# Paged attention in a five-layer kernel: own keys weighed through zero-padded 128-row values, own columns of two heads turned together, normalisation moved to the output stage

**Profile.** One profiled execution on the slowest core, in us unless ns is written; L12 is line 12 of the kernel. 1 busy time (PEld: TensorE's weight loads), 2 busy tenths in 40 slices (PEclk: granted clock), 3 DMA queues, 4 the chain that ended last, 5 costly groups with the idle time before them and its releaser, 6 DMA issues. The chain is left out here.

```text
span 3095.4 us, 60250 instructions
## 1 busy us (share of the span) xinstructions
PE 2869.6 (93%) x16652; PEld 2328.8 (75%) x16652; DVE 1786.9 (58%) x4737; ACT 1411.7 (46%) x3919; POOL 811.7 (26%) x1072
## 2 busy tenths in 40 slices
PE   5858488999999969999999999999999999879999
PEld 4334326888888858888888888888888888768887
DVE  3642376878777126666666666666666666532222
ACT  2720395666566324555455555545554455321111
POOL 0100014666666112322232223222322232000000
PEclk8879798999999979999999999999999999989999
DMA  6322332323333254434444434443444344343332
GB/s 218 128 55 92 134 105 80 107 94 105 94 101 99 106 182 140 158 140 141 135 155 142 141 134 156 142 141 134 153 145 141 134 152 147 113 149 121 117 131 79
DMA packets 229582, 397.65 MB, mean 128 GB/s; under 512 B 23661, under 2 KB 114029, under 8 KB 229494
## 3 DMA queue, kind: packets, MB, share of 16 engines
q1 hardware_dynamic: 192630, 262.39, 25.1%
q0 software_dynamic: 36864, 134.23, 13.1%
HBM read 295.90 MB, written 100.66 MB: 128 GB/s over the span
## 5 line engine op out<-in xcount | busy, mean ns | idle before, releaser
L1283 ACT ACTIVATE at_probs<-at_scores,at_least 128x544 f32<-128x544 f32 x512 | 382.8, 748 | 761.5 <-DVE at_least L1224 666.3
L1149 PE MATMUL at_psS<-at_K,at_Q 128*128 128x256 f32 (+1 forms) x2048 | 608.8, 420 | 15.5 <-POOL at_K L1055 15.5
L1224 DVE CUSTOM_DVE_ANT_0 at_scores<-at_psS,at_mask 128x544 f32<-128x544 f32 x512 | 370.6, 724 | 187.5 <-PE at_psS L1149 183.4
L1149 PEld LDWEIGHTS at_psS<-at_K,at_Q 128*128 128x128 f32 x2048 | 348.5, 190 | 104.6 <-issue 15.7
L960 POOL TENSOR_TENSOR pr_m<-pr_u,crossed 128x256 f32<-128x256 f32 x320 | 356.1, 1133 | 211.6 <-DVE pr_u L913 211.6
L1173 PEld LDWEIGHTS at_psO<-at_PT,at_V 128*128 128x128 f32 x2048 | 308.8, 191 | 57.3 <-DMA at_V<-in_L_cond_v_cache,at_rows_slot 3.1
L812 PE MATMUL pr_ps<-pr_WH,XH 128*128 128x512 f32 x768 | 316.3, 412 | 0.0
L1173 PE MATMUL at_psO<-at_PT,at_V 128*128 128x128 f32 x2048 | 311.4, 275 | 2.7 <-DMA at_V<-in_L_cond_v_cache,at_rows_slot 2.2
L1179 PE MATMUL at_psO<-at_PT,at_V 128*128 128x128 f32 x2048 | 312.3, 275 | 0.0
L1160 PE MATMUL at_psP<-ident,at_probs 128*128 128x128 f32 x2048 | 309.4, 274 | 2.0 <-DVE at_probs L1248 1.5
L812 PE MATMUL pr_ps<-pr_WH,XL 128*128 128x512 f32 x768 | 303.3, 395 | 0.0
(11 more groups left out here) (155 smaller groups left out, 4648.2 us busy)
## 6 DMA issues: line engine op xcount, KB each, us to landing
qT<-pr_turned_out SPq DMA_DIRECT2D x128, 256.0 KB, 2.3
at_Q<-qT SPq DMA_DIRECT2D x64, 512.0 KB, 3.3
oT<-at_out SPq DMA_DIRECT2D x64, 512.0 KB, 5.4
ol_o<-oT SPq DMA_DIRECT2D x32, 1024.0 KB, 6.8
l0w_nat<-in_L_cond_weight SPq DMA_DIRECT2D x16, 1024.0 KB, 5.4
x<-l_y_row SPq DMA_DIRECT2D x48, 256.0 KB, 2.0
l_x_row<-x SPq DMA_DIRECT2D x32, 256.0 KB, 2.7
l2w_nat<-in_L_cond_weight SPq DMA_DIRECT2D x8, 1024.0 KB, 6.6
```

Of the source, the lines that this page charges most:

```text
L1149: last = nc.tensor.matmul(part.rearrange("p (n k) -> p n k", k=PSIZE), Q[:, s, h, :], K[:, s, pages, h, :], start=True, stop=True)
L1224: nc.vector.tensor_tensor_reduce(out=scores[:, h % 2, :], in0=psS[:, h % 2, FROM:FROM + KEYS], in1=mask[:, s, :], scale=-SCALE, scalar=-MA ...
L1283: nc.scalar.activation(probs[:, h % 2, :], scores[:, h % 2, :], ACT.Exp, bias=least[:, h % 2:h % 2 + 1], scale=-1.0, accum_out=total[:, h ...
```

**Timings so far.**

- time, median of 3 runs: 3102.7 us (3102.53 to 3103.99)
- span of the profiled execution: 3095.4 us
- TensorE busy (matmul) over the span: 2869.6 us, 93%
- VectorE, ScalarE, GpSimd busy: 58%, 46%, 26%
- mean granted TensorE clock: 0.964
- first attention scores to last own product (from windows): about 1155 to 2690 us
- TensorE, VectorE, ScalarE busy from 1600 to 2000 us, granted clock: 399.85, 269.69, 201.88 of 400 us, 1.00
- output products: from 2741 us to the end, TensorE busy 280.00 of 280 us from 2800 to 3080 us
- load of half a tile of the output layer (1 MB), issue to landing: 6.8 us median
- subtraction over half a tile on VectorE (128x2048), mean: 2.29 us
- DMA busy share from 2800 to 3080 us: 0.33

**Computes.**

```python
# layer 3, B = 64 batches, S = 32 own tokens, 32 query heads, 8 key heads of D = 128, L = 512 cached keys
q = rope(rmsnorm(x @ Wq.T)); k = rope(rmsnorm(x @ Wk.T)); v = x @ Wv.T
kc = k_cache[block_table].reshape(bsz, L, HK, D)      # 16 pages of 32 keys for each batch
vc = v_cache[block_table].reshape(bsz, L, HK, D)
k_all = concatenate([kc, k], axis=1); v_all = concatenate([vc, v], axis=1)
scores = einsum('bqhd,bkhd->bhqk', q, k_all) * SCALE
scores = where(valid, scores, -1e30)                  # cached keys beyond the batch's length; own keys are valid
probs = softmax(scores, axis=-1)
o = einsum('bhqk,bkhd->bqhd', probs, v_all)
return o.reshape(bsz, seqlen, HQ * D) @ Wo.T          # added to x
```

**Modification.**

- The own keys of a batch are loaded both ahead of the cached pages and behind them. Even heads take the order cached, own; odd heads own, cached. The probabilities of a whole batch lie side by side, so that own columns of heads 2p and 2p+1 are adjacent (64 columns), with 32 cached columns on either side.
- One transpose of 128 columns turns the own columns of both heads. The own values stand in a tile of 128 rows per head that is zero outside the head's 32 rows, so each head's own product runs over 128 rows.
- The value products of four heads gather in one PSUM bank, and one copy takes four heads out of it.
- TensorE's order in a step becomes: scores of h+2, all of the cached product of h, after odd h the own products of two heads, the transposes of h+1, after even h the own transpose of the pair.
- The probabilities aren't normalised in attention. The sums are kept, turned and inverted once at its end and stored; the output layer loads the inverses broadcast to all partitions and multiplies its input by them before splitting it.

Long runs of removed lines, which stand in the listing above, are left out of the diff.

```diff
-        K = c.sb("at_K", [P, 2, NPP + 1, HK, PSIZE])
-        V = c.sb("at_V", [P, 2, CH + 1, HK * DH])
+        K = c.sb("at_K", [P, 2, NPP + 2, HK, PSIZE])
+        V = c.sb("at_V", [P, 2, CH, HK * DH])
+        V_own = c.sb("at_V_own", [P, 2, HK, DH])
...
-        mask = c.sb("at_mask", [P, 2, KEYS])
-        scores, probs = c.sb("at_scores", [P, 2, KEYS]), c.sb("at_probs", [P, 2, KEYS])
+        mask = c.sb("at_mask", [P, 2, S + L + S])
+        scores, probs = c.sb("at_scores", [P, 2, KEYS]), c.sb("at_probs", [P, HK * KEYS])
         least = c.sb("at_least", [P, 2])
-        total, inverse = c.sb("at_total", [P, 2]), c.sb("at_inverse", [P, 2])
-        PT = c.sb("at_PT", [P, 2, CH + 1, P])
+        sums, totals = c.sb("at_sums", [P, 2, HK]), c.sb("at_totals", [P, UNITS])
+        totals_inv = c.sb("at_totals_inv", [P, UNITS // P, P])
+        PT, PT_own = c.sb("at_PT", [P, 2, CH, P]), c.sb("at_PT_own", [P, 2, P])
         psS = c.ps("at_psS", [P, 2, 2 * BANK])
-        psP, psX, psO = c.ps("at_psP", [P, CH, P]), c.ps("at_psX", [P, BANK]), c.ps("at_psO", [P, 2, BANK])
+        psP, psX, psO = c.ps("at_psP", [P, CH, P]), c.ps("at_psX", [P, BANK]), c.ps("at_psO", [P, 2, QUAD, P])
...
-                sp.dma_start(K[:, s, NPP, :, :].rearrange("d h k -> d (h k)").rearrange("d (c m) -> d c m", c=2),
-                             kT_own[b]).then_inc(k_loaded[s], 16)
+                for n in (0, NPP + 1):
+                    sp.dma_start(K[:, s, n, :, :].rearrange("d h k -> d (h k)").rearrange("d (c m) -> d c m", c=2),
+                                 kT_own[b]).then_inc(k_loaded[s], 16)
             def load_own_values(b, s):
-                sp.dma_start(V[0:S, s, CH, :], v_own[b]).then_inc(v_own_loaded[s], 16)
+                by_place = v_own[b].rearrange("s (p j d) -> s j p d", p=PAIRS, j=2)
+                for j in range(2):
+                    sp.dma_start(V_own[j * S:(j + 1) * S, s, j::2, :], by_place[:, j, :, :]).then_inc(
+                        v_own_loaded[s], 16)
...
+                    sp.wait_ge(closed, b * PAIRS + PAIRS)
                     load_own_values(b + 2, s)
...
         @block.gpsimd
         def _(pool):
+            nc.gpsimd.memset(V_own[:], 0.0).then_inc(v_own_zeroed, 1)
             nc.gpsimd.iota(keyi[:], pattern=[[1, L]], base=0, channel_multiplier=0).then_inc(counted, 1)
             for j in range(BPT):
...
                 unit = b * HK + h
                 if h == 0:
-                    wait_loads(pe, k_loaded[s], b, s, 2)
+                    wait_loads(pe, k_loaded[s], b, s, 3)
                     for sem, pages in ((k_act, ACTS), (k_dve, DVES), (k_pool, POOLS)):
                         pe.wait_ge(sem, b * len(pages) + len(pages))
                 if not known(b) or unit >= 2:
                     pe.wait_ge(masked, unit - 1)
-                for start, pages in ((FROM, slice(0, LEFT)), (BANK, slice(LEFT, NPP + 1))):
+                first = 1 - h % 2
+                for start, pages in ((FROM, slice(first, first + LEFT)), (BANK, slice(first + LEFT, first + NPP + 1))):
                     part = psS[:, h % 2, start:start + (pages.stop - pages.start) * PSIZE]
                     last = nc.tensor.matmul(part.rearrange("p (n k) -> p n k", k=PSIZE), Q[:, s, h, :],
                                             K[:, s, pages, h, :], start=True, stop=True)
...
             def turn(b, h):
                 unit = b * HK + h
-                pe.wait_ge(normed, unit + 1)
+                pe.wait_ge(exped, unit + 1)
                 if not known(b) or unit >= 1:
                     pe.wait_ge(cached_kept, unit)
-                    pe.wait_ge(own_kept, unit)
+                start = h * KEYS + h % 2 * S
                 for n in range(CH):
...
+                    last = nc.tensor.transpose(psP[:, n, :], probs[:, start + n * P:start + (n + 1) * P], ident[:])
+                last.then_inc(turned, 1)
+            def turn_own(b, p):
+                pair, start = b * PAIRS + p, p * 2 * KEYS + L
+                if not known(b) or pair >= 1:
+                    pe.wait_ge(own_kept, pair)
+                nc.tensor.transpose(psX[:, 0:P], probs[:, start:start + P], ident[:]).then_inc(own_turned, 1)
+            def weigh(b, s, h):
+                unit, q = b * HK + h, h // QUAD
                 if h == 0:
                     wait_loads(pe, v_loaded[s], b, s, CH)
-                    wait_loads(pe, v_own_loaded[s], b, s, 1)
+                if h % QUAD == 0 and (not known(b) or b * 2 + q >= 2):
+                    pe.wait_ge(out_kept, b * 2 + q - 1)
                 pe.wait_ge(cached_kept, unit + 1)
...
+                for n in range(CH):
+                    last = nc.tensor.matmul(psO[:, q, h % QUAD, :], V[:, s, n, h * DH:(h + 1) * DH],
+                                            PT[:, h % 2, n, :], start=h % QUAD == 0 and n == 0, stop=False,
+                                            skip_group_check=True)
+                last.then_inc(weighted, 1)
+            def weigh_own(b, s, p):
+                if p == 0:
+                    wait_loads(pe, v_own_loaded[s], b, s, 2)
+                pe.wait_ge(own_kept, b * PAIRS + p + 1)
+                for h in (2 * p, 2 * p + 1):
+                    last = nc.tensor.matmul(psO[:, h // QUAD, h % QUAD, :], V_own[:, s, h, :], PT_own[:, p % 2, :],
+                                            start=False, stop=h % QUAD == QUAD - 1, skip_group_check=True)
+                last.then_inc(closed, 1)
             score(0, 0, 0)
             score(0, 0, 1)
...
                         score(*at(b, s, h + 2))
-                    weigh_start(b, s, h)
+                    weigh(b, s, h)
+                    if h % 2 == 1:
+                        weigh_own(b, s, h // 2)
                     if exists(b, h + 1):
-                        turn(b, h + 1)
-                    weigh_end(b, s, h)
+                        turn(b + (h + 1) // HK, (h + 1) % HK)
+                    if h % 2 == 0:
+                        turn_own(b, h // 2)
             batches(nc.tensor, body)
+            pe.wait_ge(sums_kept, B)
+            pe.wait_ge(cached_kept, UNITS)
+            for n in range(UNITS // P):
+                last = nc.tensor.transpose(psP[:, n, :], totals[:, n * P:(n + 1) * P], ident[:])
+            last.then_inc(sums_turned, 1)
         @block.vector
...
+                    nc.vector.tensor_scalar(mask[:, s, S:S + L], keyf[:], lensf[:, ds(b, 1)], MASKED, ALU.is_ge,
                                             ALU.mult).then_inc(mask_made, 1)
                     dve.wait_ge(mask_made, b + 1)
                 dve.wait_ge(scored, unit + 1)
+                if not known(b) or unit >= 2:
+                    dve.wait_ge(exped, unit - 1)
                 dve.sem_inc(scores_seen, 1)
+                first = (1 - h % 2) * S
                 nc.vector.tensor_tensor_reduce(out=scores[:, h % 2, :], in0=psS[:, h % 2, FROM:FROM + KEYS],
-                                               in1=mask[:, s, :], scale=-SCALE, scalar=-MASKED, op0=ALU.add,
+                                               in1=mask[:, s, first:first + KEYS], scale=-SCALE, scalar=-MASKED, op0=ALU.add,
                                                op1=ALU.min, accum_out=least[:, h % 2:h % 2 + 1]).then_inc(masked, 1)
...
+            def keep_own(b, p):
+                pair = b * PAIRS + p
+                dve.wait_ge(own_turned, pair + 1)
+                if not known(b) or pair >= 2:
+                    dve.wait_ge(closed, pair - 1)
+                nc.vector.tensor_copy(PT_own[:, p % 2, :], psX[:, 0:P]).then_inc(own_kept, 1)
+            def keep_out(b, s, q):
+                dve.wait_ge(closed, b * PAIRS + q * 2 + 2)
+                if q == 0 and (not known(b) or b >= 2):
                     dve.wait_ge(stored[s], (b // 2) * 16 if known(b) else (b - s) * 8)
...
-            def normalise(b, h):
-                unit, r = b * HK + h, h % 2
-                dve.wait_ge(exped, unit + 1)
-                nc.vector.reciprocal(inverse[:, r:r + 1], total[:, r:r + 1]).then_inc(inverted, 1)
-                dve.wait_ge(inverted, unit + 1)
-                nc.vector.tensor_scalar(probs[:, r, :], probs[:, r, :], inverse[:, r:r + 1], None,
-                                        ALU.mult).then_inc(normed, 1)
+                nc.vector.tensor_copy(out[:, s, q * QUAD:(q + 1) * QUAD, :], psO[:, q, :, :]).then_inc(out_kept, 1)
+            def keep_sums(b, s):
+                dve.wait_ge(exped, b * HK + HK)
+                nc.vector.tensor_copy(totals[:, ds(b * HK, HK)], sums[:, s, :]).then_inc(sums_kept, 1)
             for n in DVES:
                 gather(dve, nc.vector.tensor_copy, 0, 0, n, k_dve)
             mask_scores(0, 0, 0)
-            normalise(0, 0)
             mask_scores(0, 0, 1)
-            keep_own(0, 0)
             def body(b, s):
                 for h in range(HK):
-                    if exists(b, h + 1):
-                        normalise(b, h + 1)
```

(99 more changed lines are left out.)

10 lines of the change are left out of this document (removed).

**Forecast.** It took TensorE's stream to bound attention, then the chain through the copy behind an exp: 133 us saved, less about 3 and about 9 given back, net about 121, so 2980 us, range 2895 to 3035.

**Effect.** Faster: a run takes 3.4% less time than it did.

The changed kernel took 2996.9 us (median of 4 runs, 2993.3 to 2997.8) against 3102.6 before: a ratio of 0.966 (95% interval 0.9647 to 0.9673), 105.7 us less. The span of its profiled execution is 2991.6 us.

What follows compares the result with a forecast made beforehand.

Steps and rivals of the forecast that it cites:

- the 32-row product: In attention's TensorE stream: 128 rows remove 0.19 us of the product, a 0.10 drain and 0.08 in the scores, per head.
- The new bound: In attention: the copy behind an exp holds two heads to 3.66 + 1.76 = 5.4 us, 2.7 each; TensorE alone 2.53.
- Attention's gain: Attention stage: from 2.96 us a head to 2.7, 0.26 x 512 = 133 us saved.
- The normalisation: VectorE in attention: loses 0.5 us of normalising per head, but waits on the same chain, so no gain was counted.
- Ahead of the output: Before the first output tile: about 3 us for inverse sums and memset, about 9 for doubled load and multiply.
- The output tiles: Output stage, later tiles: some 22 us each hides the doubled load of 6.8 us and the 2.3 us multiply.
- half a transpose a head: TensorE in attention: half an own transpose of 0.11 us saved per head, part of about 0.43 us.

**Why the prediction was right in its direction and size, and where it was wrong.**

The prediction said 2980 us for a measured 2996.9; before was 3102.6. That it came so close is in part luck, as its misses cancel: attention gained 20 us more than was said, and the output stage cost 38 us that were put at nothing.

**The main cause: the 32-row product.** The change gained mostly because the product of the own part no longer runs through 32 rows. It was said that in TensorE's stream this product costs 0.19 us beyond its work, a drain ahead of it 0.10 and the scores behind it 0.08. Shown: with nothing but the own part padded with zeros to 128 rows, the old kernel took 2998.8 us against 3100.4, nearly as much as the whole change gained. In its timeline the own product takes 0.23 us to the next scores (0.41 before), the two products ahead of it 0.44 (0.54 before) and the scores behind it 0.91 to the next product (1.02 before). These 0.39 us a head would be 200 us; attention got only 99.8 us shorter, as waits took their place: from 1200 to 2500 us TensorE's weight loads waited 47.6 us for VectorE's multiply and 78.4 for the copy of the turned head. The Trainium skill ("TensorEngine Tiling (Array Packing)", Key Properties) says that a change of tiling mode drains TensorE. The trace agrees: the 0.10 ahead of the product and the 0.18 behind it went with the 32-row form. The Trainium skill ("TensorE: Matmul & The Clock Gate", LDWEIGHTS (loading the stationary operand)) says that a 32x128 weight load takes as long as a 128x128 one; here they took 182 and 192 ns, which is close to it.

**The new bound: right.** It was said that TensorE alone would need 2.53 us a head, and that the chain of scores, mask, exp, copy and product would hold it at 2.7. Measured 2.69, where two smaller misses cancel: of the 5.38 us of two heads 3.50 lie ahead of the odd head's product (3.66 were said) and 1.88 behind its start (1.76 were said), as the four products with a weight load that had to wait take 1.00 us for 0.88. With the copy of the turned head put ahead of the next exp on ScalarE, and nothing else changed, the kernel took 2941.2 us at 2.59 us a head. So the chain held at least 0.1 us a head. Of the 0.06 us above the 2.53 that were said for TensorE alone, part is waiting too: from 1200 to 2500 us the weight load of the product still waited for the copy 126 times, 30.0 us together. Attention's gain was undersized, 153 us for 133: the head of 2.96 us that it started from was a single one, and the stage's mean was 2.99 (17 of the 20 us); the rest is 2.69 against 2.70.

**The normalisation: wrong.** It was said that taking it off VectorE counts for nothing, as VectorE waits on the same chain. Putting it back into the changed kernel, with the old output layer, made attention 93.4 us longer. VectorE was busy for only 259 of 400 us there; but the multiply stands in its queue ahead of the next mask, so the mask starts 1.87 us after the scores in place of 1.37, and mask, exp, copy and product all move. The sum still came out, since it took the mask to start 1.39 us after the scores, as in the old kernel's heads of 2.96 us; with the multiply in place and shorter heads that no longer holds, and with the padding alone it was 1.39 us in one head and 1.73 in the next. Net of what the output side gave back the move was worth 43 us by stages (93.4 less 50.3), and 27 between the padded kernel and the same one normalised outside, without pairs (76.8 less 49.6).

**Ahead of the output: right in size.** 12 us were said, 13.6 measured, the reciprocal of 128x512 from PSUM among it with 3.35. Single executions spread here: this stretch took 64.8 to 70.0 us in five kernels that normalise outside attention, and 54.7 to 57.6 in three that do it inside.

**The output tiles: wrong.** It was said that some 22 us per tile hide the doubled load and the multiplies. The stage grew by 37.8 us. The step that failed took the load against TensorE's tile time, and left out that the loads of a tile are issued only behind the addition and store of the tile two before it, and that this addition stands in VectorE's queue behind the subtractions of the tile between. So load, multiply, cast, subtraction and addition form a loop. Kernel after, timeline of VectorE, of the DMA issues and of the first product of the next tile, and under it the windows (core us, then busy us of each engine, granted clock, DMA share, GB/s) of TensorE's wait and of the time behind it:

```profile
2718.16 2.29 DVE L1468 TENSOR_TENSOR ol_OL<-ol_o,ol_OH 128x2048 fp32r<-128x2048 f32 x1
...
2725.57 0.68 DVE L1477 TENSOR_TENSOR ol_y_row<-ol_ps,ol_x_row 128x512 f32<-128x512 f32 x1
2726.41 0.37 SPq L1424 DMA_DIRECT2D out<-ol_y_row  x1
...
2727.61 0.38 SPq L1412 DMA_DIRECT2D ol_o<-oT  x1
...
2735.75 2.29 DVE L1463 TENSOR_TENSOR ol_o<-ol_o,ol_inv 128x2048 f32<-128x2048 f32 x1 [9.50 <-DMA ol_inv<-inverse]
2741.59 2.29 DVE L1463 TENSOR_TENSOR ol_o<-ol_o,ol_inv 128x2048 f32<-128x2048 f32 x1 [3.54 <-DMA ol_inv<-inverse]
2743.79 4.48 DVE L1468 TENSOR_TENSOR ol_OL<-ol_o,ol_OH 128x2048 fp32r<-128x2048 f32 x2
2746.13 0.79 PE L1498 MATMUL ol_ps<-ol_WH,ol_OH 128*128 128x512 f32 x1 [3.05 <-DVE ol_OL L1468]
```

```profile
2694.00:2697.60 3.60, 0.73 (x4) 0.27 (x2) 3.60 (x3) 1.90 (x1) 0.00 (x0) 1.00 0.00 0
2697.60:2701.50 3.90, 3.82 (x10) 3.01 (x11) 2.82 (x3) 0.00 (x0) 0.00 (x0) 0.56 0.00 0
2701.50:2742.00 40.50, 40.50 (x180) 33.53 (x179) 12.39 (x7) 5.73 (x3) 0.00 (x0) 1.00 0.66 233
```

The four loads end 15.3 us after the addition has (2726.25 to 2741.59), then come a multiply and a subtraction, and TensorE starts its next tile at 2746.13. The buffer of the first half was free again after its subtraction, at 2720.45, but the load into it stands behind the store in the queue of DMA issues and went out at 2727.61; no run issued it earlier. With the inverse sums loaded for the first tile only and used for all (the later tiles are then scaled by sums that are not theirs), and the multiplies kept, the stage took 354.1 us (before 354.4, changed 392.2) and the kernel 2956.6 us: the second load is what makes the loop longer than TensorE's work on a tile. Working half by half on VectorE, with all loads kept, left it at 388.1 us (kernel 2987.9), so the order of multiplies and subtractions accounts for at most 4 of the 38 us.

**Pairs, groups of four and the new order: a cost.** The prediction counted half a transpose a head as gain. A kernel with padding and outside normalisation, but one own transpose a head, copies head by head and the old order, took 2969.0 us, with attention 23.3 us shorter than in the changed one. Against the kernel before, timed beside each, it is a ratio of 0.9589 (interval 0.9572 to 0.9605) and the changed one of 0.966 (0.9647 to 0.9673), about 22 us apart; the plain times differ by 28, but the kernel before also took 5.8 us less on that chip. TensorE's saved transpose brought no gain that shows while the chain binds. By the timeline of the changed kernel both own products fall behind the product of the odd head: 3.50 us up to it plus 1.88 behind it are the 5.38 us of two heads, against 2 x 2.65 = 5.30 with equal heads, and 256 x 0.08 is 20 us. This is an estimate from two timelines; which of the three parts costs it was not tried one by one.

**What to carry to other kernels.**

In this stream of 128-row products a lone 32-row product cost more than a zero-padded 128-row one; try the padding alone first, it was most of this change. Before moving an operation to another stage, ask what stands behind it in its engine's queue rather than whether its own user waits, and at its new place follow the loop from load issue to the store that releases the next issue, and set that against the tile's time. Once an in-order chain binds, look at the order of instructions on the engines of the chain: swapping two of them on ScalarE, which was busy 237 of 400 us, took 53.8 us off attention here, while half a transpose a head less on the busy TensorE brought no gain that shows. No run put together what helped: padding, equal heads, the copy ahead of the exp and a lighter load of the inverse sums.

**What the runs showed of the hardware.**

After a wait of some 3 us in the output stage, ahead of which TensorE had started a product every 0.23 us at a granted clock of 1.00, the granted clock was 0.56 over the next 3.9 us. That is a mean of the two levels: for eight 512-column products the next start came 0.42 to 0.50 us later (1.2 GHz), for the ones behind them 0.23 (2.4 GHz), and the clock was 1.00 again. The starts of all 1536 products of the stage show seven waits in the changed kernel, 3.0 to 4.6 us without a product each, and none in the kernel before. The waits add up to 24.8 us, and the products that start at the wide spacing cost 12.7 us more than in the kernel before. Together they are 37.5 of the 37.8 us, so a third of that loss is clock and not waiting.
